# Routed rows written into expert lists in the dense part, read back as plain tiles, and results added by DMA into two sums

## The edit

- In the dense part a row of 288 fp32 (1152 bytes: the 256 features, the 16 weights of the token, its id) is built, and the scatters write the whole row into the expert's list in DRAM. The rows' and ids' own stores are gone; zeros are stored to `sum_b`. The weights are worked out in the routing of the same chunk.
- Padding rows are written behind each list's end in the last chunk. Which list each tile reads is worked out in the last chunk too, beside the shared expert's products.
- In the expert part the sync engine loads each list's 128 rows with a plain DMA into a buffer of two groups, once the result of the same tile two groups earlier has been added. GpSimd is left with one indirect DMA a tile, which adds the result rows in DRAM to one of two sums, alternately; each waits for the one before it into the same sum. VectorE reads the tile's expert from memory and applies the weight in the product of the hidden rows.
- The end loads the two sums in 8 pieces each, adds them and stores.

```diff
-JOINS = 16
 ROWS = TOKENS // P
 LISTS = TOKENS * TOPK // P + E
+SPAN = TOKENS + P
+XW = 288
+WCOL, IDCOL = D, D + E
+LISTED = E * SPAN + E * P
+SUMS = 2
 PICKED = TOKENS * TOPK
+JOIN = 8
...
         def groups(eng, fn):
-            fn(0)
-            with eng.Fori(0, GROUPS - 2) as t:
-                fn(t + 1)
-            fn(GROUPS - 1)
+            fn(0, 0, 0)
+            fn(1, 1, 0)
+            with eng.Fori(0, GROUPS // 2 - 2) as t:
+                fn(t * 2 + 2, 0, t + 1)
+                fn(t * 2 + 3, 1, t + 1)
+            fn(GROUPS - 2, 0, GROUPS // 2 - 1)
+            fn(GROUPS - 1, 1, GROUPS // 2 - 1)
...
                 def store_acc():
                     sp.wait_ge(*pair_done.at(turn, "D1"))
-                    sp.dma_start(acc[bass.ds((c - 1) * CHUNK, CHUNK), :].rearrange("(t p) d -> p t d", p=P),
+                    sp.dma_start(sum_a[bass.ds((c - 1) * CHUNK, CHUNK), :].rearrange("(t p) d -> p t d", p=P),
                                  x1[:, :, :]).then_inc(acc_out, 16)
                 if turn.kind == "last":
                     sp.wait_ge(*pair_done.before(turn, "W1"))
                     expert_weights(range(EARLIER))
+                    sp.wait_ge(lists, 1)
+                    for e in range(E):
+                        at = sp.value_load(pad_at[0:1, e:e + 1], min_val=e * SPAN, max_val=e * SPAN + TOKENS)
+                        sp.dma_start(listed[bass.ds(at, P), :], padrow[:, :]).then_inc(pad_out, 16)
                     sp.wait_ge(*pair_full.at(turn, SHARED_UP[-1]))
                     expert_weights(range(EARLIER, EARLY))
...
                     expert_weights(range(EARLY, EARLY + 3))
                     store_acc()
-                    sp.wait_ge(id_out, scattered(CHUNKS))
-                    sp.dma_start(tab[:, :, :], ids.rearrange("(g p n) o -> p g (n o)", p=P, n=P)).then_inc(table_in, 16)
                     expert_weights(range(EARLY + 3, E))
                 elif turn.shared:
                     store_acc()
                 if turn.front:
-                    sp.wait_ge(*norm2.at(turn, "xn2"))
-                    sp.dma_start(xn2_rows[bass.ds(c * CHUNK, CHUNK), :].rearrange("(t p) d -> p t d", p=P),
-                                 xn2[:, :, :]).then_inc(xn2_out, 16)
+                    sp.dma_start(sum_b[bass.ds(c * CHUNK, CHUNK), :].rearrange("(t p) d -> p t d", p=P),
+                                 padrow[:, 0:D].unsqueeze(1).to_broadcast([P, TT, D])).then_inc(zero_out, 16)
+                if turn.kind == "first":
+                    sp.dma_start(sum_a[TOKENS:TOKENS + P, :], padrow[:, 0:D]).then_inc(zero_out, 16)
+                    sp.dma_start(listed[E * SPAN:LISTED, :].rearrange("(e p) d -> p e d", p=P),
+                                 padrow[:, :].unsqueeze(1).to_broadcast([P, E, XW])).then_inc(pad_out, 16)
+            sp.wait_ge(consts, 1)
             steps(sp, turn_)
-            sp.wait_ge(acc_out, 16 * CHUNKS)
...
+            sp.wait_ge(pad_out, 16 * (E + 1))
+            sp.wait_ge(id_out, scattered(CHUNKS))
+            sp.wait_ge(lists, LISTS_SET)
+            def group(g, odd, half):
+                for j in range(GROUP):
+                    n = g * GROUP + j
+                    if isinstance(n, int):
+                        row = of_list[0:1, 1, n // P, n % P:n % P + 1]
+                    else:
+                        row = of_list[0:1, 1, :, :].rearrange("o h p -> o (h p)")[:, bass.ds(n, 1)]
+                    at = sp.value_load(row, min_val=0, max_val=LISTED - P)
+                    if not isinstance(g, int) or g >= 2:
+                        sp.wait_ge(sent[j], (g - 1) * 16)
+                    sp.dma_start(xg[:, odd * GROUP + j, :], listed[bass.ds(at, P), :]).then_inc(got[odd * GROUP + j], 16)
+            groups(sp, group)
+            for j in range(GROUP):
+                sp.wait_ge(sent[j], 16 * GROUPS)
+            for i in range(JOIN):
+                for n, s in enumerate(sums):
+                    sp.dma_start(part[:, n, i, :], s[0:TOKENS, :].rearrange("(p i n) d -> i p (n d)", p=P, i=JOIN)[i]
+                                 ).then_inc(part_in[i], 16)
+            sp.wait_ge(o_out, 16 * JOIN)
...
+                def lists_by_row():
+                    pe.wait_ge(lists, TABLES_SET)
+                    for what in range(2):
+                        for h in range(2):
+                            at = (what * 2 + h) * P
+                            mm = pe.matmul(scr[0:1, 0, at:at + P], tab[:, what, h:h + 1], ident[:, :], start=True, stop=True)
+                    mm.then_inc(lists_t, 1)
...
+                        shared_up(1, 2, 3, 4)
+                        lists_by_row()
+                        shared_up(5)
...
-            pe.wait_ge(table_in, 16)
...
+            def turn_rows(g, odd, half, j):
+                b, at = j % 2, odd * GROUP + j
+                pe.wait_ge(got[at], (half + 1) * 16)
                 if j >= 2:
                     pe.wait_ge(*tile_done(xt_lo_done, g, j, 2))
                 for k in range(KD):
-                    mm = pe.transpose(ring[:, 0, b, k * P:(k + 1) * P], xg[:, j, k * P:(k + 1) * P], ident[:, :])
+                    mm = pe.transpose(ring[:, 0, b, k * P:(k + 1) * P], xg[:, at, k * P:(k + 1) * P], ident[:, :])
                 mm.then_inc(xt_full[j], 1)
...
+                        turn_rows(g + 1, 1 - odd, half + odd, j)
...
+                    if turn.front and turn.shared and n == 2:
+                        odds_tanh()
+                def odds_tanh():
+                    act.wait_ge(*routed.at(turn, "less"))
+                    nc.scalar.activation(odds[:, :], odds[:, :], ACT.Tanh, scale=0.5).then_inc(*logit_out.did(turn, "odds"))
+                def copy_rows():
+                    act.wait_ge(id_out, scattered({"steady": turn.t, "tail": CHUNKS - 2, "last": CHUNKS - 1}[turn.kind]))
+                    act.wait_ge(*norm2.before(turn, "xn2"))
+                    nc.scalar.copy(xrow[:, :, 0:D], xn2[:, :, :]).then_inc(*logit_out.did(turn, "row"))
+                def among_shared(n):
+                    if n == 2:
+                        half_tanh()
+                    if n == 4:
+                        copy_rows()
...
+                        copy_rows()
+                        odds_tanh()
...
+            for i in range(JOIN):
+                act.wait_ge(summed, i + 1)
+                act.dma_start(out.rearrange("(p i n) d -> i p (n d)", p=P, i=JOIN)[i], part[:, 0, i, :]).then_inc(o_out, 16)
...
                 dve.wait_ge(id_out, scattered({"steady": turn.t, "tail": CHUNKS - 2, "last": CHUNKS - 1}[turn.kind]))
                 V.tensor_copy(slot_u[:, :], slot_f[:, :, :].rearrange("p t k -> p (t k)")).then_inc(*routed.did(turn, "slotu"))
-                V.tensor_scalar(idval[:, :], idval[:, :], float(TOPK * CHUNK), None, ALU.add).then_inc(*routed.did(turn, "id"))
...
             def lists_in_use():
-                NTOK, NLIST, UPTO, BASE = range(4)
...
+                NTOK, NLIST, UPTO, STEP = range(4)
+                note(V.tensor_copy(pad_at[:, :], filled[0:1, :]))
                 note(V.tensor_tensor(em[:, NTOK, :], filled[:, :], first_slot[:, :], ALU.subtract))
-                note(V.tensor_tensor(lots.rearrange("p (e j) -> p e j", e=E),
-                                     em[:, NTOK, :].unsqueeze(2).to_broadcast([P, E, ROWS]),
+                note(V.tensor_tensor(lots[:, :, :], em[:, NTOK, :].unsqueeze(2).to_broadcast([P, E, ROWS]),
                                      list_start[:, :].unsqueeze(1).to_broadcast([P, E, ROWS]), ALU.is_gt))
-                note(V.tensor_reduce(em[:, NLIST, :], lots.rearrange("p (e j) -> p e j", e=E), AX_X, ALU.add))
+                note(V.tensor_reduce(em[:, NLIST, :], lots[:, :, :], AX_X, ALU.add))
                 note(V.tensor_tensor_scan(em[:, UPTO, :], ones_row[:, 0:E], em[:, NLIST, :], 0.0, ALU.mult, ALU.add))
-                note(V.tensor_tensor(em[:, BASE, :], em[:, UPTO, :], em[:, NLIST, :], ALU.subtract))
...
+                note(V.tensor_scalar(em[:, STEP, :], em[:, NLIST, :], float(-P), float(SPAN), ALU.mult, ALU.add))
+                over = [P, 2, E]
+                note(V.tensor_tensor(below[:, 0, :, :], em[:, UPTO, :].unsqueeze(1).to_broadcast(over),
+                                     list_no[:, :].unsqueeze(2).to_broadcast(over), ALU.is_le))
+                V.tensor_reduce(tab[:, 0, :], below[:, 0, :, :], AX_X, ALU.add)
+                note(V.tensor_tensor(below[:, 1, :, :], below[:, 0, :, :], em[:, STEP, :].unsqueeze(1).to_broadcast(over),
+                                     ALU.mult))
+                note(V.tensor_reduce(tab[:, 1, :], below[:, 1, :, :], AX_X, ALU.add))
+                note(V.tensor_scalar(tab[:, 0, :], tab[:, 0, :], float(E - 1), None, ALU.min))
+                note(V.tensor_tensor(tab[:, 1, :], tab[:, 1, :], list_row[:, :], ALU.add))
+                assert list_steps == TABLES_SET
             def lists_experts():
...
```

(163 more changed lines are left out.)

159 lines of the change are left out of this document (12 added, 147 removed).

## The program it belongs to

```python
# first half: layernorm, causal gated average ("attention" of this layer), SwiGLU, residual -> x
h = layernorm(x)
p = softmax(h @ gate_w.T)
topk_w, topk_idx = top_k(p, 4)                 # E = 16 experts, K = 4
topk_w = topk_w / topk_w.sum(-1)
combine = (one_hot(topk_idx, 16) * topk_w[..., None]).sum(1)
shared = silu_mul(h @ shared_gate_up.T, 704) @ shared_down.T * sigmoid(h @ shared_gate_vec.T)
for e in range(16):                            # sparse part
    sparse += silu_mul(h @ w_gu[e].T, 176) @ w_d[e].T * combine[:, e, None]
out = x + (h + shared + sparse)
```

## Baseline

| what | value |
|---|---|
| time, median of 3 runs | 1189.62 us (1185.63 to 1196.32) |
| span of the profiled execution | 1200.7 us; no separate time of that execution is given |
| PE busy | 934.9 us (78%) |
| POOL busy | 666.8 us (56%) |
| DVE busy | 747.1 us (62%) |
| ACT busy | 494.9 us (41%) |
| DMA moved | 91.76 MB, 76 GB/s over the span |

### Its profile

One profiled execution on the slowest core, in us unless ns is written; L12 is line 12 of the kernel. 1 busy time (PEld: TensorE's weight loads), 2 busy tenths in 40 slices (PEclk: granted clock), 3 DMA queues, 4 the chain that ended last, 5 costly groups with the idle time before them and its releaser, 6 DMA issues.

```text
span 1200.7 us, 19918 instructions
## 1 busy us (share of the span) xinstructions
PE 934.9 (78%) x5552; PEld 808.7 (67%) x5553; DVE 747.1 (62%) x1917; ACT 494.9 (41%) x1025; POOL 666.8 (56%) x633
## 2 busy tenths in 40 slices
PE   3189996995998999999999751598898888888600
PEld 2177884884886887878878540498788888887500
DVE  4766865864866859678686571554444444444398
ACT  3455335334335354363453241455454545544300
POOL 5052464463466385574764480577777777777500
PEclk9699997997999999999999785699999999999855
DMA  6001009019007031010100668533333333333398
GB/s 254 0 1 37 18 1 33 20 7 28 18 3 33 17 18 35 0 35 17 18 1 18 124 57 130 160 105 103 104 100 105 100 102 104 100 105 100 127 407 311
DMA packets 50016, 91.76 MB, mean 76 GB/s; under 512 B 11265, under 2 KB 32257, under 8 KB 49473
## 3 DMA queue, kind: packets, MB, share of 16 engines
q1 hardware_dynamic: 27376, 49.06, 21.7%
q0 software_dynamic: 18000, 38.10, 10.9%
q10 hardware_dynamic: 4608, 4.20, 1.0%
HBM read 59.54 MB, written 31.78 MB: 76 GB/s over the span
## 4 chain that ended last, share of the span: by engine, by line
issue 28%; POOL 24%; PE 19%; DMA 16%; DVE 9%; ACT 3%; POOLq 0%; SPq 0%; DVEq 0%; ACTq 0%
DMA xg<-xn_rows,take_now 12%; PE ring L460 12%; POOL ids L1376 9%; POOL hid_lo L1321 8%; DVE sums L1263 3%; PE scr L460 3%; POOL res L1369 3%; PE ring L610 3%; DMA ids<-idval,slot_u 2%; POOL picked L1392 1%; DMA ain<-acc 1%; POOL sc L1360 1%; ACT xt_hi L804 1%; POOL sc L1356 1%; PE ring L630 1%
## 5 line engine op out<-in xcount | busy, mean ns | idle before, releaser
L1321 POOL TENSOR_TENSOR hid_lo<-hid,hid_hi 128x512 fp32r<-128x512 f32 x112 | 160.0, 1437 | 205.7 <-ACT hid_hi L702 205.3
L1387 POOL DMA_INDIRECT xg<-xn_rows,take_now x144 | 141.5, 982 | 77.7 <-issue 37.8
L1392 POOL DMA_INDIRECT picked<-ysb,put_now x144 | 142.1, 987 | 47.3 <-issue 33.2
L1376 POOL DMA_INDIRECT ids<-idval,slot_u x128 | 134.1, 1047 | 37.1 <-issue 37.1
L460 PE MATMUL ring<-y_hi,whi 128*128 128x512 f32 x256 | 102.5, 400 | 36.8 <-issue 24.7
L460 PE MATMUL ring<-whi,hid_hi 128*128 128x256 f32 x448 | 127.7, 285 | 2.9 <-POOL hid_lo L1321 2.9
L460 PE MATMUL ring<-feat_hi,whi 128*128 128x512 f32 x288 | 119.1, 413 | 13.3 <-DVE hid L913 10.7
L460 PE MATMUL ring<-wlo,hid_hi 128*128 128x256 f32 x448 | 126.8, 283 | 0.0
L460 PE MATMUL ring<-whi,hid_lo 128*128 128x256 f32 x448 | 126.8, 283 | 0.0
L1230 DVE TENSOR_TENSOR eh<-eg,ring 128x176 f32<-128x176 f32 x144 | 48.6, 338 | 121.8 <-ACT eg L817 121.8
L460 PE MATMUL ring<-feat_lo,whi 128*128 128x512 f32 x288 | 116.3, 404 | 5.5 <-issue 5.5
(11 more groups left out here) (207 smaller groups left out, 2450.6 us busy)
## 6 DMA issues: line engine op xcount, KB each, us to landing
zin<-picked SPq DMA_DIRECT2D x32, 512.0 KB, 12.1
eraw<-w_up SPq DMA_DIRECT2D x16, 352.0 KB, 8.9
xin<-x SPq DMA_DIRECT2D x8, 512.0 KB, 5.6
xn_rows<-xn SPq DMA_DIRECT2D x8, 512.0 KB
acc<-x SPq DMA_DIRECT2D x8, 512.0 KB, 2.9
ain<-acc SPq DMA_DIRECT2D x32, 128.0 KB, 10.3
out<-sums ACTq DMA_DIRECT2D x32, 128.0 KB, 5.7
wraw<-w SPq DMA_DIRECT2D x3, 1024.0 KB, 9.7
```

Source lines behind the costliest of these rows:

```text
L1321: G.tensor_tensor(hid_lo[:, f, :], hid[:, silu.events[turn.kind].index(event) % 2, :], hid_hi[:, f, :].bitcast(F32), ALU.subtract).then_in ...
L1376: G.indirect_dma_start(out=ids, out_offset=bass.IndirectOffsetOnAxis(ap=slot_u[:, i:i + 1], axis=0), in_=idval[:, i:i + 1], in_offset=None ...
L1387: G.indirect_dma_start(out=xg[:, j, :], out_offset=None, in_=xn2_rows, in_offset=bass.IndirectOffsetOnAxis(ap=take_now[:, j:j + 1], axis=0 ...
L1392: G.indirect_dma_start(out=picked, out_offset=bass.IndirectOffsetOnAxis(ap=put_now[:, j:j + 1], axis=0), in_=ysb[:, j, :], in_offset=None) ...
```

## Expected

The prediction took the closed loop, 11.3 us a group, to bound the expert part. Plus 38, minus 29, minus 17 and minus 3 us gave minus 11, 1179 us; a slightly shorter loop made it 1173 us, range 1110 to 1235.

## On the chip

Slower: a run takes 5.7% more time than it did.

The kernel takes 1257.93 us (1252.55 to 1259.78, 4 runs) against 1188.76 us before: slower, ratio 1.0569, 95% interval 1.0525 to 1.0613. The profiled execution spans 1255.5 us, that of before 1200.7 us, so the two traces place 55 of the 69 us.

What follows compares the result with a forecast made beforehand.

Steps and rivals of the forecast that it cites:

- The bound before: Expert part, kernel before: GpSimd's eight indirect DMAs of about 0.98 us, with gaps about 0.3 us, take 10.2 us a group.
- TensorE's own pace: Expert part: TensorE needs about 9.0 us a group; if the loop hides, 9.1 us gives about 1105 us.
- The mechanism: Expert part: a tile's load waits for its result of two groups earlier; a group lasts at least 4.5 us plus the loop.
- the size of the loop: Expert part: 4.5 us plus copy 0.6, scatter 2.4, load about 2.5, adding 1.3: 11.3 us a group, plus 38 us.
- The additions: Expert part: what reading and adding in DRAM costs beyond the 2.4 us scatter, taken at 1.3 us; no row shows it.
- The other two stages: End after the last scatter: minus 29 us. Between dense and expert parts: minus 17 us and minus 3 us.
- The slower way that the prediction named: Expert part: adding scatter 3 us more than plain, group 13 us, kernel near 1238 us; any slower outcome had 0.30.
- slightly shorter loop: Expert part: called the likeliest case, it takes the forecast from 1179 to 1173 us.

## Afterwards

### Why the forecast of 1173 us was wrong

The main cause of the outcome: in the expert part each plain load of a tile's rows waits until the result of the same tile two groups earlier has been added in DRAM, and with this closed loop a group of four tiles lasts 13.13 us instead of 10.02, 111 us over the part. With that wait alone moved (ids copied out of the buffer, load waits for the copy and the weighted product) the kernel took 1131.36 us instead of 1257.93, and a group 9.56 us; the ratio to the kernel before went from 1.0569 to 0.9461.

- **The bound before**, eight indirect DMAs a group on GpSimd, was put at 10.2 us; by the result tiles it is 10.02 us. TensorE's own pace of about 9.0 to 9.1 us was right too: 9.19 us with that wait moved and the additions left out.
- **The mechanism** was named ahead: the load that waits for the sum closes a loop, and a group lasts 4.5 us plus the way round. These 4.5 us, from the second tile's transposes to the end of its down projection as they lie inside a group, were exact: with eight unused transposes keeping TensorE busy in its wait, the chain of waits shows 853.90 to 858.39 us, 4.5 us.
- **The step that failed is the size of the loop**, 11.3 us a group forecast, 13.13 measured. At full clock (TensorE kept busy in its wait) one round of 12.61 us reads: from the end of the down projection to the start of the scatter 1.14 us (859.53 less 858.39) where 0.6 was taken. Of it the copy is 0.4 us, and GpSimd, still issuing the first tile's scatter until 859.05, starts the next 0.5 us after that; with the additions left out an issue took 0.96 instead of 1.55 us, and this hand-over was 1.16 us all the same, so what sets it stays open. The scatter with its addition takes 3.74 us where 2.4 and 1.3 were taken. From landing to transposes it is 3.2 us (866.51 less 863.27) where 2.5 was taken; without the additions it was 2.3 (865.44 less 863.15). The hand-over and the load are 1.3 us above the forecast together.
- **The clock was not in the sum at all.** In the kernel after, TensorE idled 2.3 to 2.9 us before the first tile's transposes in 12 of the 15 groups between 846 and 1035 us (2.49 us before those at 900.22, for one), and its mean granted clock in the expert part fell from 1.00 to 0.90, a mix of its two levels, 2.4 and 1.2 GHz. Six matmuls of the up projection then took 1.60 us of the chain instead of 0.99. Eight transposes without use in that wait brought the clock to 1.00, the group from 13.13 to 12.32 us and the kernel from 1257.93 to 1235.13: 0.8 us a group. The Trainium skill (TensorE: Matmul & The Clock Gate, "HAM oscillation — how this bites in real kernels") describes such a kernel, in which a DMA wait that recurs before every tile lets the clock fall each time. The traces show the same pattern: 0.90 in the closed loop, 1.00 as soon as the waits are partly filled or shortened; the waits here, at most 2.9 us, are shorter than those that the Trainium skill gives for its kernel.
- **The additions** were taken at 1.3 us a group, and 12.32 less 11.09 = 1.2 us was measured with and without them, both at full clock. The number is right in part by luck. It was meant as the scatter's own longer way, 2.4 plus 1.3 us; in the chain without additions the scatter still took 3.31 us, so 0.4 us of the saving is the scatter, and 1.0 us is that the load behind it took 2.08 instead of 3.04 us. The additions were not the main cause: with them left out a group still took 11.09 us and the kernel 1182.25 us against 1196.16 for the kernel before beside it. That the adds into one sum take turns is real as well: with the load's wait moved, one started every 4.64 us, and leaving the additions out there took 13 us off the expert part. The Trainium skill (DMA: Bandwidth & Descriptors, "Rules for kernel authors") states why they must: an accumulating DMA reads its destination and writes it later, so another write in between is lost. No run here tried it without the turns, nor with more sums or a buffer of three groups.
- **The other two stages** came out near the forecast: the end fell from 69.3 to 42.7 us (-27, forecast -29). The result tiles start 30 us earlier where 17 and 3 us, 20 in all, were forecast: the last rows scattered land 6.5 us after issue where the last 4-byte ids took 18.8 us, and the table's load and the gather no longer follow. The traces show this; no run isolated it.
- **Put together**: the forecast took +38 us for the expert part, and it was +111. About 8 us of that gap is counting: 11.3 us a group against the measured 10.02 over 35.75 groups is +46. The rest, 1.83 us a group, is the hand-over (0.54), the load (0.74) and the clock (0.81); they add up to 2.1 because the round read above is 0.3 us longer than the mean group of its trace. The slower way that the prediction named, a group of 13 us and 1238 us, came close, though by the wrong term: it blamed an adding scatter 3 us dearer than the plain one. A last step from 1179 to 1173 us, for a "slightly shorter loop", rested on no row and went the wrong way; each unlisted term of a loop makes it longer. The range's top of 1235 us lay below even this named way, and that way let only the scatter vary and held every other term fixed.

### What to carry to other kernels

When a busy engine is relieved, look for what now waits on whom across iterations: add every hand-over on the way round (copy, an issue already under way on the queue engine, landing, load, semaphore), divide by the number of iterations that the buffers allow, and compare with the old bound. If a buffer is held only for a few bytes, such as the index column here, copy those out and free it: that was worth 127 us here. The loop runs through TensorE's matmuls too, so if TensorE will idle for long in each round, price them at the lower clock as well: waits of up to 2.9 us cost 0.8 us a group here, while waits of at most 1.0 us left the clock at 1.00.

### What the runs showed of the hardware that was not expected

- An indirect scatter of 128 rows of 1 KB with addition in DRAM held GpSimd 1.55 us and landed 3.8 us after its issue; the plain one held it 0.96 us and landed after 2.4 to 3.3 us.
- With the additions left out the plain loads in the closed loop landed in 2.4 us in the median instead of 2.5 to 2.6, and those in the chain in 2.1 instead of mostly 2.6 to 3.1. With the load's wait moved it was 2.1 us in the median without additions and 2.5 with them. The adding scatters slow the loads beside them.
- With the load's wait moved, the scatters took 45.5% of the 16 DMA engines' time for 10.88 MB with addition, and 16.4% for 11.28 MB without, both in 200 us.
- Unused transposes in a recurring wait of mostly 2.3 to 2.9 us raised the mean granted clock from 0.90 to 1.00 and made the kernel 23 us faster.
